# Decoder layer: normalization of the second batch, eviction of the first values and place of two projections in the opening

### What does this kernel compute?

```python
x = x + attn(layernorm(x), Wq_down, Wk_down, Wv_down, Wq_up_c, ..., Wc)      # 16 heads of 16, causal
x = x + xattn(layernorm(x), ctx, ctx, mask, w_q, b_q, w_k, b_k, w_v, ...)    # 16 heads of 16, masked
x = x + ffn(layernorm(x), router_w, router_b, w1, b1, w2, b2)                # 8 experts, 512 tokens each

def layernorm(x, eps=1e-5):
    m = mean(x); v = var(x)
    return (x - m) / sqrt(v + eps)

# inside attn
q = concat([q_c, apply_rope(q_e, cos, sin)])      # the same for k
scores = where(causal, q @ k.T / sqrt(16), -inf)
y = softmax(scores) @ v @ Wc
```

### Which lines change?

The second batch's statistics (turn 1's "ln") and deviations ("norm") move ahead of turn 0's first projection in the list. Its "scale" moves from GpSimd to VectorE, between turn 0's projections (1,0) and (1,1). The values of turn 0 are evicted by ScalarE instead of VectorE. Turn 1's second projection moves from after the first maxima product (`u` = -28) to right behind its first projection (`u` = -44), ahead of all maxima. The separate list for the statistics goes away, since the step now stands in the same place of `STEPS`.

```diff
--- before.py
+++ after.py
@@ -63,7 +63,7 @@
 
 def by_scalar(s):
 
-    return s[0] == "xt3" or (s[0] in ("qk", "v") and is_cross(s[1]) and (s[0] == "v" or s[2] == 0))
+    return s[0] == "xt3" or (s[0] == "v" and (is_cross(s[1]) or s[1] == 0)) or (s[0] == "qk" and is_cross(s[1]) and s[2] == 0)
 
 
 def second_reader(s):
@@ -98,13 +98,14 @@
         far, near, own, after = (SPAN * (t + i) for i in (-2, -1, 0, 1))
         put(far - SPAN + 14, "xload", t)
 
-        put(far - 4 if t == 1 else far + 10, "ln", t)
-        put(far - 4 if t == 1 else far + 13, "norm", t)
-        put(far - 4 if t == 1 else far + 15, "scale", t)
+
+        put(far - 30 if t == 1 else far + 10, "ln", t)
+        put(far - 28 if t == 1 else far + 13, "norm", t)
+        put(far - 12 if t == 1 else far + 15, "scale", t)
         put(far + (17 if t == 1 else 23), "xt", t, 0)
         put(far + (18 if t == 1 else 27), "xt", t, 1)
         for i in range(4):
-            at_qk = far + ((19, 36, 43, 50) if t == 1 else (35, 43, 51, 59))[i]
+            at_qk = far + ((19, 20, 43, 50) if t == 1 else (35, 43, 51, 59))[i]
             put(at_qk, "qk", t, i // 2, i % 2)
             put(at_qk + 2, "rotate", t, i // 2, i % 2)
             put(at_qk + 4, "split_qk", t, i // 2, i % 2)
@@ -486,7 +487,7 @@
                     if kind == "norm":
                         pool.wait_ge(stats_ready, s[1] + 1)
                         deviation(0)
-                    elif kind == "scale":
+                    elif kind == "scale" and s[1] != 1:
                         t = s[1]
                         if t > 0:
                             pool.wait_ge(m_ready, M[("xt", t - 1, 1)] + 1)
@@ -827,7 +828,10 @@
                         nc.scalar.activation(xnt[:, k, :], bank, ACT.Copy).then_inc(h_done, 1)
                     elif kind == "v":
                         t = s[1]
-                        act.wait_ge(pv_done, GROUPS * (t - 1))
+                        if t == 0:
+                            act.wait_ge(pool_prep, 3)
+                        else:
+                            act.wait_ge(pv_done, GROUPS * (t - 1))
                         for i in range(2):
                             out = vals[:, t % 2, 2 * s[2] + i, 0:H * VW].rearrange("p (h e) -> p h e", e=VW)[:, :, 0:DH]
                             last = nc.scalar.activation(out, bank[:, i * C:(i + 1) * C].rearrange("p (h d) -> p h d", h=H), ACT.Copy)
@@ -915,6 +919,14 @@
                             nc.vector.tensor_tensor_reduce(out=bank, in0=bank, in1=tri[:, S - keys:S], scale=1.0, scalar=-3.0e38,
                                                            op0=ALU.add, op1=ALU.max,
                                                            accum_out=mx[:, g % 2, at:at + 1]).then_inc(max_done, 1)
+                    elif kind == "scale" and s[1] == 1:
+
+                        dve.wait_ge(pool_chain, 12)
+                        dve.wait_ge(m_ready, M[("xt", 0, 1)] + 1)
+                        for tt in range(TT):
+                            last = nc.vector.tensor_scalar(out=xn[:, tt, :], in0=xin[:, tt, :], scalar1=mv[:, 0, tt, 0:1],
+                                                           scalar2=lnw[:, 0, 1, tt:tt + 1], op0=ALU.subtract, op1=ALU.mult)
+                        last.then_inc(xn_ready, 1)
                     if kind == "rest":
                         s = s[1:]
                         kind = s[0]
@@ -959,8 +971,6 @@
                                                            op1=ALU.subtract).then_inc(m_free, 1)
                     elif kind == "v":
                         t = s[1]
-                        if t == 0:
-                            dve.wait_ge(pool_prep, 3)
                         if t >= 2:
                             dve.wait_ge(pv_done, GROUPS * (t - 1))
                         for i in range(2):
@@ -1001,8 +1011,6 @@
                         nc.vector.tensor_tensor(out=res, in0=bank.rearrange("p (i c) -> p i c", i=2), in1=res,
                                                 op=ALU.add).then_inc(m_free, 1)
 
-            statistics = [("ln", 1)]
-
             def low_qk(i):
                 dve.wait_ge(prep_hi, i + 1)
                 for ct in range(KT):
@@ -1037,10 +1045,9 @@
             dve.wait_ge(prep_hi, 3)
             nc.vector.tensor_tensor(out=wv[:, 1, :, :], in0=turned[2].rearrange("p (a c) -> p a c", a=KT),
                                     in1=wv[:, 0, :, :].bitcast(F32), op=ALU.subtract).then_inc(prep_lo, 1)
-            run(statistics)
             run(STEPS[second:third])
             dve.wait_ge(small_loaded, 80)
-            run([s for s in STEPS[third:fourth] if s not in statistics])
+            run(STEPS[third:fourth])
             dve.wait_ge(prep_hi, 4)
             nc.vector.tensor_tensor(out=wo[:, 1, :, :], in0=wc_raw.rearrange("p (a c) -> p a c", a=KT),
                                     in1=wo[:, 0, :, :].bitcast(F32), op=ALU.subtract).then_inc(prep_lo, 1)
```

### Where does the old version spend its time?

The page is one execution under the profiler, slowest core; times in us unless marked ns, Lnnn a source line. Parts: engine busy times, 40 slices in busy tenths (PEclk is TensorE's granted clock), DMA queues, the critical chain, the costliest instruction groups (busy, mean ns, idle before and its releaser), DMA issues. The chain is left out here.

```text
span 1253.4 us, 21880 instructions
## 1 busy us (share of the span) xinstructions
PE 1123.4 (90%) x7616; PEld 669.1 (53%) x7616; DVE 970.3 (77%) x2636; ACT 711.6 (57%) x1429; POOL 590.2 (47%) x680
## 2 busy tenths in 40 slices
PE   5599999999999999999999999999995218999996
PEld 2355555555555555445454454544342217888895
DVE  6678988888889789888888898988862578676652
ACT  6026555545555656776767777676763104566552
POOL 5666576765868563535353535341123004354523
PEclk9669999999999999999999999999999558999998
DMA  5541534515436345252525252433110605444412
GB/s 174 118 102 36 129 77 101 119 39 132 95 94 144 90 109 128 76 114 73 120 68 120 69 119 88 100 76 78 35 45 25 191 1 162 126 111 110 116 21 34
DMA packets 89329, 117.93 MB, mean 94 GB/s; under 512 B 12065, under 2 KB 59105, under 8 KB 89090
## 3 DMA queue, kind: packets, MB, share of 16 engines
q1 hardware_dynamic: 83074, 107.97, 33.5%
q0 software_dynamic: 6144, 8.52, 4.1%
HBM read 48.63 MB, written 16.91 MB: 52 GB/s over the span
## 5 line engine op out<-in xcount | busy, mean ns | idle before, releaser
L805 ACT ACTIVATE probs<-ps_st 128x512 f32<-128x512 f32 (+3 forms) x1024 | 476.7, 519 | 252.3 <-PE ps_st L638 247.7
L658 PE MATMUL ps_p<-kst,qst 63*128 63x512 f32 (+3 forms) x1024 | 371.6, 428 | 14.8 <-DVE mx L915 13.3
L638 PE MATMUL ps_st<-qst,kst 64*128 64x512 f32 (+3 forms) x1024 | 362.7, 419 | 9.5 <-ACT probs L805 8.5
L913 DVE TENSOR_REDUCE mx<-ps_p 128x1 f32<-128x512 f32 x512 | 325.5, 682 | 58.6 <-PE ps_p L658 58.5
L638 PEld LDWEIGHTS ps_st<-qst,kst 64*128 64x128 f32 x1024 | 166.3, 186 | 264.0 <-ACT probs L805 216.3
L915 DVE CUSTOM_DVE_ANT_0 ps_p<-ps_p,tri 128x128 f32<-128x128 f32 (+3 forms) x512 | 239.3, 514 | 16.2 <-PE ps_p L658 14.3
L619 PE MATMUL ps_o<-probs,vals 128*32 128x512 f32 (+3 forms) x2048 | 232.6, 527 | 0.0
L658 PEld LDWEIGHTS ps_p<-kst,qst 63*128 63x128 f32 x1024 | 169.2, 187 | 29.4 <-DVE mx L915 21.1
L466 POOL TENSOR_SCALAR lnw<-mv 128x4 f32<-128x4 f32 x24 | 5.0, 210 | 282.9 <-DVE mv L899 282.7
L528 POOL TENSOR_SCALAR_AFFINE_SELECT probs<-probs 128x512 f32<-128x512 f32 x128 | 79.5, 635 | 102.8 <-ACT probs L805 102.8
L1224 POOL DMA_INDIRECT out_dram<-moe_part,moe_ids x32 | 58.7, 1834 | 75.4 <-DVE moe_part L1580 69.0
(11 more groups left out here) (232 smaller groups left out, 1930.2 us busy)
## 6 DMA issues: line engine op xcount, KB each, us to landing
qst<-qk_h SPq DMA_DIRECT2D x64, 256.0 KB, 4.7
kst<-qk_h SPq DMA_DIRECT2D x64, 256.0 KB, 5.0
qst<-qk_l SPq DMA_DIRECT2D x32, 256.0 KB, 5.3
kst<-qk_l SPq DMA_DIRECT2D x32, 256.0 KB, 5.2
moe_w1r<-in_w_dram SPq DMA_DIRECT2D x8, 1024.0 KB, 5.1
moe_w2r<-in_w_dram SPq DMA_DIRECT2D x8, 1024.0 KB, 10.0
xin<-in_x_dram SPq DMA_DIRECT2D x8, 512.0 KB, 3.8
xres<-in_x_dram SPq DMA_DIRECT2D x8, 512.0 KB, 4.1
```

The lines of the kernel that those rows point to most:

```text
L638: last = nc.tensor.matmul(out, kst[rows, t % 2, pair, kt * P:(kt + 1) * P], qst[rows, t % 2, pair, lo:S], start=True, stop=not masked)
L658: last = nc.tensor.matmul(ps_p1[:, i % 3, 0:keys], qst[rows, t % 2, pair, qt * P:(qt + 1) * P], kst[rows, t % 2, pair, 0:keys], start=True ...
L805: nc.scalar.activation(probs[:, kt, j, 0:n], ps_st[:, i % 2, 0:n], ACT.Exp, scale=float(DH) ** -0.5).then_inc(exp_done, 1)
L913: nc.vector.tensor_reduce(mx[:, g % 2, at:at + 1], bank, AX.X, ALU.max).then_inc(max_done, 1)
```

### What were the times without the change?

| | before |
|---|---|
| median of 3 runs | 1254.28 us (1253.1 to 1254.59) |
| profiled execution, its own time | 1255.11 us |
| span of its profile | 1253.4 us |
| TensorE matmul busy | 1123.4 us, 90% |
| VectorE busy | 970.3 us, 77% |
| ScalarE busy | 711.6 us, 57% |
| GpSimd busy | 590.2 us, 47% |

### Did it help?

The kernel needs nearly the same time, 0.38% less.

| | before | after |
|---|---|---|
| median | 1254.30 us (12 runs, 1251.71 to 1258.15) | 1249.15 us (12 runs, 1246.13 to 1253.13) |
| span of the profiled execution | 1253.4 us | 1246.6 us |

The ratio is 0.9962 with a 95% interval of 0.9948 to 0.9976: the change makes the kernel faster by 5 us, with 3.0 to 6.5 us inside the interval. The forecast was 1246 us; the time lies in its range, with 5.2 us gained of the 8.3 us that it named.

The account below looks back on a forecast made before the run. The prediction took TensorE, working through its list in order, to bound the kernel once attention is rolling. First maxima 4.5 us earlier plus 3.2 us for the projection gave 7.7 us, so 1246.5 us; it predicted 1246 us, range 1239 to 1251.

Parts of the forecast that it names:

- TensorE waits 7.94 us for GpSimd's scaling, and that wait goes away.: Opening, ahead of the second batch's transposes: TensorE's 7.94 us wait ends, and the transposes follow the value products directly.
- The second batch's first projection starts near 45 us instead of 52.7.: Opening, TensorE behind the second batch's transposes: its first projection was to start near 45 us instead of 52.7.
- The scaling takes 1.4 to 2 us on VectorE.: Second batch's scaling on VectorE: estimated from the statistics' four 128x256 passes at 1.40 us, perhaps 2 us beside busy GpSimd.
- The first maxima start 4.5 us earlier, held by the last stacking transfer, issued 1.5 us later.: First maxima: last stacking transfer, issued at 44.47 before, goes 1.5 us later, lands near 51; start 4.5 us before 55.57.
- A projection in the wait saves another 3.2 us.: Second batch's second projection, moved ahead of the first maxima into TensorE's waiting time: saves the 3.16 us it cost between maxima.
- Later steps keep the gain.: After the opening, TensorE works through its list in order, so later steps keep the 7.7 us: 1246.5 us.
- Denser work may bring the full clock forward.: TensorE's clock: denser early work may advance full speed by some microseconds; the reverse, half clock 20 us longer, costs 10 us.

### Why was the prediction right in its direction and too large in its size?

The main cause of the gain: in the opening TensorE no longer stands 7.9 us in front of the second batch's transposes, and the time won there is used up to the next limit, the landing of the stacking transfers, with one projection in the wait that is left. Counted from TensorE's first projection, its first product for the row maxima (the first maxima) starts 3.0 us earlier (27.81 against 30.85), and its first product of the second pass (the first scores) 5.9 us earlier (47.18 against 53.08). The kernel takes 1249.15 us instead of 1254.30 (ratio 0.9962, interval 0.9948 to 0.9976), so the 5.9 us last to the end within the uncertainty.

- "TensorE waits 7.94 us for GpSimd's scaling, and that wait goes away." Right. The transposes come 5.9 us earlier, with no idle time before them. With the scaling alone put back on GpSimd they waited 5.4 us again, and 2.8 of the 5.2 us gained were lost (1251.96 us).
- "The second batch's first projection starts near 45 us instead of 52.7." It started at 44.73, but by luck: this execution's first projection began 1.8 us earlier in absolute time. Counted from it, the gain was 6.2 us (21.84 against 28.02) and not 7.7. The forecast had left out a new wait: the scaling on VectorE delayed the read of a bank that the value products needed, and TensorE stood 2.0 us for it. It didn't count in the end, since TensorE then waited 3.0 us for the transfers anyway.
- "The scaling takes 1.4 to 2 us on VectorE." Wrong: 3.75 us beside GpSimd's rotation. Little came of it, because the fourth rotation, which took 6.2 us beside GpSimd, then ran in 4.0 us with GpSimd idle for most of it; its end slipped by 1.3 us where 1.5 were expected.
- "The first maxima start 4.5 us earlier, held by the last stacking transfer, issued 1.5 us later." This is the step that failed, by 1.5 us: it was 3.0 us. The limit was named rightly, its time was not. The last transfer was not issued later (19.69 us after the first projection, before 19.75), because the transfers of the fourth rotation had been queued behind those of GpSimd's second rotation and had that much slack. But it took 8.0 us to land, where the forecast had put about 5 and the same transfer before the change took 6.3. What came 1.6 us later was the first transfer (10.70 against 9.12). The forecast put the deviations at nothing, "where GpSimd waits anyway"; in fact they held GpSimd's first rotation back by 1.3 us, and its first operation took 0.3 us longer. With the deviations left out the first transfer was issued at 9.13 again. Twelve transfers of 256 KB ran without a pause, at 209 to 219 GB/s where they were alone, and the last landed 17.0 us after the first issue, as in the kernel before (16.9 us). So the landing moved with the first issue, from 26.1 to 27.7. Before the change TensorE came there only at 30.85: 4.8 us of room were open, less the 1.6 us that the change itself took from them. I read the landing off the last issue, as if a transfer in a full queue took the usual 5 us.
- "A projection in the wait saves another 3.2 us." Right, and only there. Put back amid the maxima, it moved the first scores by 3.2 us and the time to 1253.05 us. Moved alone on the kernel before, where no transfer was being waited for, it left the first scores where they were, and the time at 1.0014 of before (interval 1.0001 to 1.0028).
- "Later steps keep the gain." Right for these two: from the first to the last eviction of a sum both kernels take 855.3 us. Profiles of kernels with the same later work took up to 857.2 us.
- "Denser work may bring the full clock forward." It did so by little: counted from the first projection, the full clock came to stay 7.4 us earlier, 1.5 us more than the first scores, and the first eviction of a sum came 6.5 us earlier. The medians don't show it. In the first 76 us behind the first projection TensorE ran at the half clock for 40.9 us before and 37.6 us after; but with no more than a load held back, a kernel with the same work ran at it for 41.0 us, and its first eviction came 2.3 us later than that of the changed kernel. What single profiles win or lose there is as large as the error of the forecast.

What stays open: how much of the difference between 5.9 us at the first scores and 5.2 us in the medians is the clock's course and how much is the runs' spread (a kernel's runs lie up to 7 us apart). Leaving the deviations out altogether brought the first transfer forward by 1.6 us and no time (1248.73 us). In its profile the last transfer landed 17.9 us after the first issue and not 17.0, for a reason that no run shows, and the first maxima came only 0.6 us earlier; so the 1.6 us are a cost that the profile after shows and that no total confirms. How much of the 2.8 us lost with the scaling back on GpSimd is the half clock, at which the two projections ran there (5.1 us in place of 3.0), is open too. The value evictions were never put back on VectorE alone, so their share in the gain isn't known.

Two sentences of the Trainium skill bear on this. Its page "SBUF — State Buffer", section "Who interferes with whom", says that VectorE and GpSimd share one pair of ports as an exclusive lock, which a VectorE instruction with two SBUF inputs or in a 2-port mode needs; the trace agrees: the same 128x512 addition of VectorE (two SBUF inputs) took 1.67 us beside GpSimd's rotation and 0.69 us with GpSimd idle. The same page, section "Door 1: The DMA port swizzle", says that partitions 0 to 63 reach only half of the 16 ports and measured 196 GB/s at 1 MiB there; each stacking transfer writes within one half of the partitions, and the two stretches of 5 us between 36 and 46 us that they fill in the changed kernel show 219 and 209 GB/s, which agrees, but no run here changed the rows to test it.

### What carries over to other kernels?

When a wait is removed, look for what is ready last behind it, and date that by the first issue of its queue and the bytes in it, not by its last issue. A step moved ahead pays exactly where it fills a wait of its engine: the same move was worth 3.2 us at the first scores with the wait there and nothing without it. Work handed from one engine to another that shares its ports is to be priced beside that engine's work, and landmarks are to be counted from the last step that the change can't touch.

### What did the runs show of the hardware?

- Twelve transfers of 256 KB between SBUF tiles, issued within 8 to 11 us, ran at 209 to 219 GB/s over the 10 us after the change in which they were alone. The last one landed 6.3 us after its issue before the change and 8.0 us after it, but 16.9 to 17.1 us after the first issue in seven of eight profiles, and 17.9 us in the eighth. The medians of such transfers over the whole profile before were 4.7 to 5.3 us.
- A load of 512 KB issued 4.5 us before the last of them landed delayed it by 0.1 us at most: from the first issue to the first product that needed it 17.1 us with the load, 17.0 us without.
- VectorE's scaling by two columns of scalars, four passes of 128x256 in SBUF, took 3.75 us and 4.71 us in two profiles beside GpSimd's rotations.
- The granted clock takes another course in each execution. TensorE's clock fell from 1.00 to 0.50 (of its two levels, 2.4 and 1.2 GHz) in or right behind its stall of 2.9 to 4.3 us ahead of the value products in every profile, and what followed differed: two projections of the second batch took 3.0 us in one and 4.4 us in another kernel with the same work. The Trainium skill, page "TensorE: Matmul & The Clock Gate", section "What's actually happening", says that the level follows how busy the engine has been and that one kernel can differ from run to run; the two profiles of the unchanged kernel agree with that: one ran its last output projection at the full clock and one fell to the half clock in it, and from the last eviction of a sum to the end they lie 1.6 us apart (299.5 and 301.1 us).
